# Two attention layers on one core: the values of two neighbouring steps multiplied back to back

**Trace summary.** One profiled execution on the slowest core, in us unless ns is written; L12 is line 12 of the kernel. 1 busy time (PEld: TensorE's weight loads), 2 busy tenths in 40 slices (PEclk: granted clock), 3 DMA queues, 4 the chain that ended last, 5 costly groups with the idle time before them and its releaser, 6 DMA issues. The chain is left out here.

```text
span 3691.9 us, 48670 instructions
## 1 busy us (share of the span) xinstructions
PE 3323.3 (90%) x14548; PEld 1999.8 (54%) x14548; DVE 1934.7 (52%) x2241; ACT 1343.7 (36%) x2360; POOL 717.0 (19%) x350
## 2 busy tenths in 40 slices
PE   5999979999999927999999967299999999999957
PEld 4888854444444416878887856144444434444436
DVE  6556545545555555444444438465555555555543
ACT  1222214444444412222222222135555555555521
POOL 3313346100000011122222235330020020020025
PEclk8999979999999968999999988679999999999979
DMA  6566564444444332111111125622232232232259
GB/s 206 178 208 208 178 154 111 88 88 92 92 92 87 84 112 74 46 47 46 47 46 46 46 85 180 181 56 59 57 81 63 54 82 58 58 81 61 55 162 290
DMA packets 360733, 372.82 MB, mean 101 GB/s; under 512 B 225121, under 2 KB 264578, under 8 KB 360578
## 3 DMA queue, kind: packets, MB, share of 16 engines
q1 hardware_dynamic: 339522, 297.92, 31.8%
q0 software_dynamic: 21056, 72.92, 6.5%
HBM read 251.72 MB, written 118.49 MB: 100 GB/s over the span
## 5 line engine op out<-in xcount | busy, mean ns | idle before, releaser
L712 DVE TENSOR_REDUCE att_row_max<-att_s_bank 128x1 f32<-128x1024 f32 (+7 forms) x1072 | 1048.8, 990 | 859.1 <-PE att_s_bank L758 474.4
L692 ACT ACTIVATE att_probs<-att_t_bank 128x512 f32<-128x512 f32 (+3 forms) x1792 | 891.4, 549 | 974.9 <-PE att_t_bank L774 612.5
L793 PE MATMUL att_acc<-att_probs,att_vs 128*64 128x512 f32 (+3 forms) x3584 | 888.5, 574 | 0.0
L758 PE MATMUL att_s_bank<-att_ks,att_qs 96*128 96x512 f32 x1876 | 669.1, 442 | 83.9 <-issue 58.4
L758 PEld LDWEIGHTS att_s_bank<-att_ks,att_qs 96*128 96x128 f32 x1876 | 305.4, 196 | 699.8 <-issue 590.1
L774 PE MATMUL att_t_bank<-att_qs,att_ks 97*128 97x512 f32 (+3 forms) x1796 | 592.7, 405 | 0.0
L774 PEld LDWEIGHTS att_t_bank<-att_qs,att_ks 97*128 97x128 f32 x1796 | 337.4, 196 | 47.7 <-ACT att_probs L692 0.8
L793 PEld LDWEIGHTS att_acc<-att_probs,att_vs 128*64 128x64 f32 x3584 | 177.7, 135 | 252.1 <-issue 235.1
L1122 DVE CAST ffn_g_hi<-ffn_gelu 128x512 fp32r<-128x512 f32 x128 | 85.1, 665 | 356.0 <-ACT ffn_gelu L1035 355.6
L661 POOL TENSOR_SCALAR att_addend<-att_bits 128x8192 bf16<-128x8192 uint8 x5 | 104.5, 20903 | 821.0 <-DMA att_bits<-in_mask 821.0
L1035 ACT ACTIVATE ffn_gelu<-ffn_hid,ffn_b 128x512 f32<-128x512 f32 x128 | 88.0, 688 | 420.4 <-PE ffn_hid L1155 420.3
(11 more groups left out here) (141 smaller groups left out, 3906.0 us busy)
## 6 DMA issues: line engine op xcount, KB each, us to landing
att_qs<-scratch_q0h SPq DMA_DIRECT2D x70, 256.0 KB, 4.5
att_ks<-scratch_k0h SPq DMA_DIRECT2D x70, 256.0 KB, 6.0
att_qs<-scratch_q1h SPq DMA_DIRECT2D x70, 256.0 KB, 4.3
att_ks<-scratch_k1h SPq DMA_DIRECT2D x70, 256.0 KB, 6.0
att_vs<-scratch_v SPq DMA_DIRECT2D x132, 128.0 KB, 6.8
scratch_v<-proj_full SPq DMA_DIRECT2D x64, 256.0 KB
scratch_att<-att_att_sb SPq DMA_DIRECT2D x128, 128.0 KB
q_raw<-scratch_x POOLq DMA_DIRECT2D x10, 1024.0 KB, 9.8
```

The lines of the kernel that those rows point to most:

```text
L692: nc.scalar.activation(probs[:, u % PROBS, 0:w], t_bank[:, u % TBANKS, 0:w], ACT.Exp, scale=SCALE).then_inc(exps, 1)
L712: nc.vector.tensor_reduce(row_max[:, r % 2, h * KB + t:h * KB + t + 1], s_bank[:, s % SBANKS, 0:w], AX.X, ALU.max).then_inc(s_free[s % SBA ...
L758: last = nc.tensor.matmul(to[:, k0:k1], qs[0:ROWS, r % RING, h, t * P:(t + 1) * P], ks[0:ROWS, r % RING, h, k0:k1], start=True, stop=True)
L793: last = nc.tensor.matmul(acc[2 * DH * h:2 * DH * (h + 1), hf, at:at + w], vs[:, r % 2, j, h, :], probs[:, (2 * p + h) % PROBS, 0:w], star ...
```

**Starting point.**

- median of 3 executions: 3697.58 us (3684.20 to 3698.41)
- profiled execution, its span (no other time of it is recorded): 3691.9 us
- PE busy: 3323.3 us (90%)
- PEld busy (weight loads): 1999.8 us (54%)
- DVE busy: 1934.7 us (52%)
- ACT busy: 1343.7 us (36%)
- PE busy in 560 to 1370 us (mostly causal attention): 751.16 of 810 us
- PE busy in 2340 to 3480 us (mostly second attention): 1077.60 of 1140 us

**Computes.**

```python
# layer 0 (projections with biases)
scores = einsum('bhqd,bhkd->bhqk', Q_, K_) / D_HEAD ** 0.5
scores = where(causal, scores, -1e9)
att = einsum('bhqk,bhkd->bhqd', softmax(scores, -1), V_)
att_h = layer_norm(att_h + q)
x = gelu(att_h @ W1.T + b1) @ W2.T + b2 + att_h
# layer 1
q, k = apply_rope(q, ...), apply_rope(k, ...)
attn = einsum('bhnc,bhmc->bhnm', q, k) * SCALE
attn = softmax(where(attn_mask[:, None], -inf, attn), -1)
x = (attn @ v) @ proj_w + proj_b + query
```

**Patch.** In every step with an even number the values are left out, and in the following odd step the values of both steps are multiplied, one after the other. All waits and buffers stay as they are.

```diff
@@ -809,7 +809,9 @@
                                 by_query(i, x, s, masked)
                                 asked += 1
                             by_key(i, r + (p + 1) // NP, (p + 1) % NP, masked)
-                            values(i, r, p)
+                            if p % 2 == 1:
+                                values(i, r, p - 1)
+                                values(i, r, p)
```

**After the run.** Slower: a run takes 0.97% more time than it did.

The changed kernel takes 3725.41 us (median of 4 runs, 3724.52 to 3734.96). The kernel before takes 3694.69 us (median of 4, 3684.20 to 3698.41). The ratio is 1.0097, with a 95% interval of 1.0077 to 1.0117: slower by about 31 us.

What follows compares the result with a forecast made beforehand. TensorE was taken to set the pace in the second attention. A loss of 40 us there and a gain of 20 us in the causal attention gave plus 20, leaned to plus 30: 3728 us, range 3655 to 3790.

Steps and rivals of the forecast that it cites:

- What a change between scores and values costs: Second attention: exposed load and drain, an estimated 0.40 us for one step's two changes, removed once per pair of steps.
- The wait in the second attention: Second key scores of a pair wait for their buffer until exponentials end; estimated 0.45 to 0.65 us per pair.
- The net: Second attention, saving less wait: 256 pairs lose about 0.15 us each, 40 us.
- The causal attention: Stall estimated at 0.30 us, so 192 pairs win 0.10 us each, 20 us.
- The strongest way to the other side: Both attentions: hand-over costs little, stall 0.25 us per pair, 448 pairs each win 0.15 us, 3630 us; faster 0.28.
- The 10 us that were added for doubt: Whole kernel: sum of plus 20 us, leaned to the upper side of the uncertain stall, plus 30 us.
- the strongest rival: Rival from the experiments: bunched query scores wait for row maxima; short ones should bring the changed kernel under 3650 us.

**Why the prediction was right, and which of its terms were mis-sized.**

The prediction said 3728 us, slower by about 30; measured were 3725.4 us, 31 more than before. The main cause is a new wait on TensorE. With the values moved out of the even steps, only query scores, some 0.5 us, stand between the key scores of two steps. The exponentials of the first take 1.09 us, and with two key-score buffers the second key scores need them done. In the second attention of the changed kernel the second key scores took 0.92 us, and 0.55 us once the exponentials were cut to a quarter, which brought the program from 3725 to 3609 us. The same cut in the kernel before moved it by 0.15%, which is not clear of noise (ratio 0.9985, 0.9969 to 1.0001): there the values had covered the exponentials. The weight loads of the key scores waited for exponentials 2 times there, 0.8 us in all, and 483 times in the changed kernel, 174.4 us.

- **What a change between scores and values costs.** The prediction read 0.40 us of exposed weight load and drain into each step, from 0.22 us a score matmul and 0.86 us for the values of a step, for which it had no row. With exponentials cut to a quarter, a pair of steps with two query scores took 3.93 us in the second attention. Before, two steps of 2.13 us took 4.26: 0.33 us is saved in such a pair. On average over the second attention it is less: with quarter exponentials in both kernels that stage fell from 1104.4 to 1036.4 us over 256 pairs, 0.27 us each. The mechanism held and the term was mis-sized, 0.40 where 0.27 was measured; pairs with three query scores lose 0.39 us to a wait for a row maximum, which the prediction left out. The Trainium skill, "TensorEngine Tiling (Array Packing)", Key Properties, states that a change of tiling mode drains TensorE. The trace agrees as far as it shows: the values' weights are 64 columns wide and those of the scores 128, and the score weights that follow the values load 0.81 us after the values' last load, together with their own matmul, while the weights of a second step's values load during the first's matmuls. How much of the cost is drain and how much is load no run separates.
- **The wait in the second attention.** Predicted were 0.45 to 0.65 us a pair. Measured, as the stage with full exponentials less that with short ones: 1152.4 - 1036.4 = 116 us, 0.45 us a pair. A pair with two query scores waits 0.50 us (4.43 us against 3.93), and the weight loads list the wait 448 times in this attention, which is twice in 224 of 256 pairs; 224 times 0.50 makes 112 us. The net, predicted at 0.15 us a pair and 40 us, was 0.18 us and 47 us.
- **The causal attention.** Predicted were a saving of 0.40, a stall of 0.30 and a gain of 20 us. Measured: 767.0 us before and 747.3 with the change and quarter exponentials, 20 us saved, 0.10 us a pair over 192 pairs, and 757.2 - 747.3 = 10 us of wait, 0.05 us a pair. The sign was right and the gain, 10 us, half of what was forecast. The saving had been carried over whole from the second attention and the stall at some half of what was expected there, and both were far too large here. With the change in this attention alone, the kernel took 3682.7 us, 10 us under before. Part of the missing saving is a wait for row maxima, which the prediction put at nothing: PE waits 16.3 us for them in the changed kernel and not before, and with reductions of a quarter length the stage fell by another 17 us. Another part may be that fewer loads were exposed to begin with: in the kernel before, the weight load of the values comes after an idle stretch in all 512 steps of the second attention, but in 128 of the causal one's 384. No run tested that.
- **The strongest way to the other side**, a stall of 0.25 us a pair everywhere and 3630 us, did not come about. Its premise, a hand-over that costs little, was right: the trace shows 0.05 us from the end of an exponential to the weight load it releases. But that load and its matmul then follow in the open, and the wait was 0.45 us a pair in the second attention and 0.05 in the causal one.

So the total came out as close as it did by luck, because errors cancelled. In the second attention the saving was 0.13 us a pair smaller than read, and the wait 0.10 us smaller than the middle of its range. Between the stages, the second attention lost 7 us more than forecast, the causal one gained 10 us less, and the stages outside took 6 us less, while the sum of the terms had been 20 us: 20 + 7 + 10 - 6 = 31. The 10 us that were added for doubt happened to match. The direction of each stage is what the experiments bear out.

Row maxima were the strongest rival. They are not the cause of the loss in the second attention: with reductions of a quarter length it still took 1149.3 us, against 1152.4. But they limit what order can do. When the query scores of both steps were put between the two key scores, a pair with two of them fell to 4.05 us in the second attention, yet the program rose to 3759 us, because up to three query scores in a row ran into two score buffers. In the causal attention TensorE then waited 52.7 us for row maxima, against 16.3 in the changed kernel, and its clock fell after some of these waits. With short reductions the same order took 3635 us.

**What to carry to other kernels.**

Work that fills the gap between a producer and the reuse of its double buffer is not free to move, even when it depends on nothing there: before bunching it, compare what is left in the gap with the full turn-around of the buffer (here 1.5 us from key scores to the end of two exponentials, against 0.93 us from one key-score group to the next once nothing waited). Grouping matmuls of one shape saved the cost of a change of shape, 0.33 us per pair of steps where nothing else waited, and is worth it where the rest still covers the wait, as in the causal attention. Bunching one stream bunches others with it: each ring of buffers on the way has to be looked at.

**What the runs showed of the hardware.**

A stall did not show as idle TensorE time. While the second key scores waited for ScalarE, the matmul records of PE ran on without a gap; only the weight loads showed 0.43 and 0.30 us of idle time with the releaser.

With the query scores bunched, a wait of 1.13 us of TensorE in the causal attention was followed by a granted clock of 0.50, the lower level of 1.2 GHz, in the stretch from 802 to 804 us, and 1.00 again from 806 us. The wait alone does not decide it: it comes 31 times, once in a pair of heads, and the clock fell after 13 of them (746 to 1046 us, and at 1354). A pair of heads then took 27.2 us, and 25.6 where the clock stayed at 1.00. What makes the difference no run shows. In that kernel the granted clock of the causal attention fell to 0.93 in two stretches of 100 us; in the kernel before and in the changed one it stood at 1.00 there.
